# Blend with tokens on partitions, joined with the gate products, and routing tables built six blocks at a time

## What was changed

Blend turns o_t and x1 to tokens on partitions by transposes, two blocks of 128 tokens in a group, 18 groups, software-pipelined over the engines. Sums over channels come from ScalarE's accumulated output, the feature rows from t_hi and t_lo, which now outlive attention. The normalized rows are stored to xt from there, turned back for the gate products, and the top two are chosen; o_t holds the residual with tokens on partitions. The eight W1 pieces are split during blend. The gate stage keeps the eight W2 pieces, the ranks, and one-hot tables for six blocks in one instruction, in bfloat16, with the token's name in two halves. The tail adds the residual before the transposes, and x2 is gone.

```diff
-def blend_phase(nc, P, keep, f_hi, f_lo, o_t, den):
+def blend_phase(nc, P, w, keep, t_hi, t_lo, o_t, den, w1_hi, w1_lo, route):
+    PB = 2
+    GR = KB // PB
...
+            def rest(n):
+                pool.wait_ge(hi_cut, n + 1)
+                pool.tensor_tensor(w1_lo[:, n * 2 * HF:(n + 1) * 2 * HF], raw[n % 2][:, :], w1_hi[:, n * 2 * HF:(n + 1) * 2 * HF].bitcast(F32),
...
+            sum_f(0)
+            for n in range(128):
+                last = pool.memset(iota[:, n:n + 1], float(n))
+            last.then_inc(iota_done, 1)
+            for t in range(GR):
+                if t + 1 < GR:
+                    sum_f(t + 1)
+                if 1 <= t <= E:
+                    rest(t - 1)
...
+            turn_o(0)
+            for t in range(GR + 3):
+                if t + 1 < GR:
+                    turn_o(t + 1)
+                if t < GR:
+                    turn_x1(t)
+                if t >= 3:
+                    if t == 3:
+                        pe.wait_ge(gate_here, 32)
+                    gate(t - 3)
+                if 2 <= t < GR + 2:
+                    turn_out(t - 2)
...
+            def square(q):
+                for n in range(q * PB, q * PB + PB):
+                    act.wait_ge(m_done, n + 1)
+                    act.activation(waste[n % PB][:, :], m[n % MR], ACT.Square, accum_out=ss[:, n:n + 1]).then_inc(ss_done, 1)
...
+            def spread(q):
+                act.wait_ge(nm_done, q + 1)
+                for n in range(q * PB, q * PB + PB):
+                    act.activation(half(waste[n % PB][:, :]), blk(n), ACT.Square, bias=nm[:, n:n + 1], accum_out=vs[:, n:n + 1]).then_inc(var_done, 1)
...
+            for t in range(GR + 1):
+                if t < GR:
+                    square(t)
+                if t >= 1:
+                    add_up(t - 1)
+                if t < GR:
+                    invert(t)
+                if 1 <= t <= E:
+                    cut(t - 1)
+                if t >= 1:
+                    spread(t - 1)
...
+            for t in range(GR + 4):
+                if t < GR:
+                    mix(t)
+                if 1 <= t <= GR:
+                    add_unit(t - 1)
+                if 3 <= t < GR + 3:
+                    copy_out(t - 3)
+                if t < GR:
+                    guard(t)
+                if t >= 4:
+                    choose(t - 4)
+                if 1 <= t <= GR:
+                    center(t - 1)
+                if 2 <= t < GR + 2:
+                    norm(t - 2)
...
+def gate_phase(nc, P, w, keep, we, route):
...
+            for b in range(NH):
+                pe.wait_ge(r_done, b + 1)
+                pe.wait_ge(q_done, b + 1)
+                pe.wait_ge(l_done, b + 1)
...
+            cut(0)
+            cut(1)
+            cut(2)
+            act.wait_ge(step_done, 2)
...
+            for n in range(4, E):
                 cut(n)
...
+            act.wait_ge(row_done, 2)
+            for b in range(NH):
+                name_low(b)
...
-            for n in range(JC):
-                if n >= 2:
-                    dve.wait_ge(listed, n - 1)
-                dve.tensor_scalar(hot_r[n % 2][:, :], iota[:, :], rt[:, n:n + 1], None, ALU.is_equal).then_inc(hot_done, 1)
...
+            for b in range(NH):
+                c, j = divmod(b * NB_, KB)
+                at = slice(b * NB_, b * NB_ + NB_)
+                if b >= 2:
+                    dve.wait_ge(listed, b - 1)
...
+                dve.tensor_tensor(hot_r[b % 2][:, :, :], iota[:, :].unsqueeze(1).to_broadcast([128, NB_, 128]),
+                                  rt[:, at].unsqueeze(2).to_broadcast([128, NB_, 128]), ALU.is_equal).then_inc(r_done, 1)
...
             def join(t):
+                dve.wait_ge(y_here[t % TR], 32 * (t // TR + 1))
                 for a in range(BL):
...
+                    dve.scalar_tensor_tensor(v, v, we["v"][:, n, 0:1],
+                                             acc[:, :, n * 128:n * 128 + 128], ALU.mult, ALU.add).then_inc(first_done, 1)
```

More of the change, by code:

```diff
@@ L1475, in blend_phase @@
-        came = [s.sem(f"came{i}") for i in range(LN)]
-        gone = [s.sem(f"gone{i}") for i in range(LN)]
-        link = [s.sem(f"link{i}") for i in range(LN)]
+        ss, mx, lm, inv, sm, nm, vs, lv, rs = (s.sb(n, [128, KB]) for n in ("ss", "mx", "lm", "inv", "sm", "nm", "vs", "lv", "rs"))
+        mp = [s.sb(f"m{i}", [128, PB, C]) for i in range(MR // PB)]
+        m = [mp[i // PB][:, i % PB, :] for i in range(MR)]
+        raw = [s.sb(f"raw{i}", [128, 2 * HF]) for i in range(2)]
+        x1 = [s.sb(f"x1{i}", [128, 2, 128]) for i in range(XB)]
@@ new lines, in blend_phase @@
+        xo = [s.sb(f"xo{i}", [128, C]) for i in range(XB)]
+        xc = [s.sb(f"xc{i}", [128, PB * C]) for i in range(2)]
+        waste = [s.sb(f"waste{i}", [128, C]) for i in range(PB)]
+        ps_o, ps_x, ps_t = ([s.ps(f"{n}{i}", [128, 512]) for i in range(2)] for n in ("ps_o", "ps_x", "ps_t"))
+        ps_g = [s.ps(f"ps_g{i}", [128, 512]) for i in range(2)]
+        slot = lambda x, n: x[n // 2 % 2][:, n % 2 * C:n % 2 * C + C]
+        x1_here, stored = ([s.sem(f"{n}{i}") for i in range(XB)] for n in ("x1_here", "stored"))
@@ new lines, in blend_phase @@
+        raw_here = [s.sem(f"raw_here{i}") for i in range(2)]
+        gate_here, summed, iota_done = s.sem("gate_here"), s.sem("summed"), s.sem("iota_done")
+        o_full, x_full, t_full, g_full = (s.sem(n) for n in ("o_full", "x_full", "t_full", "g_full"))
+        f_done, m_done, ss_done, mx_done, lm_done, inv_done, x2_done = (
+            s.sem(n) for n in ("f_done", "m_done", "ss_done", "mx_done", "lm_done", "inv_done", "x2_done"))
+        mean_done, nm_done, var_done, lv_done, rs_done, out_done, c_done = (
+            s.sem(n) for n in ("mean_done", "nm_done", "var_done", "lv_done", "rs_done", "out_done", "c_done"))
@@ L1478, in blend_phase @@
+        lg_done, top_done, hi_cut, lo_cut = (s.sem(n) for n in ("lg_done", "top_done", "hi_cut", "lo_cut"))
         block = ctx.enter_context(nc.Block())
-        at = lambda x, i, ln: x[:, :, bass.ds(i * (LN * TT) + ln * TT, TT)]
-        both = lambda x: x.unsqueeze(1).to_broadcast([128, 2, TT])
-        BL = TT // 128
+        blk = lambda n: o_t[:, :, n * 128:n * 128 + 128]
+        half = lambda v: v.rearrange("p (h c) -> p h c", h=2)
+        part = lambda x, q: x[:, q * PB:q * PB + PB]
@@ L1483, in _ @@
+        lg, top, idx, iota, gw, gb = (route[n] for n in ("lg", "top", "idx", "iota", "gw", "gb"))
         @block.sync
         def _(sp):
[L1485 to L1494, removed]
@@ L1495, in _, with load_x1, weights @@
-            for ln in range(LN):
-                sp.wait_ge(gone[ln], 16 * (NTT // LN) + 16)
+            def load_x1(n):
+                if n >= XB:
+                    sp.wait_ge(x_full, n - XB + 1)
+                at = n % 3 * 128
+                sp.dma_start(x1[n % XB][:, :, :], P["x1"][n // 3][:, :, at:at + 128]).then_inc(x1_here[n % XB], 16)
+            def weights(n):
+                if n >= 2:
+                    sp.wait_ge(lo_cut, n - 1)
+                sp.dma_start(raw[n % 2][:, :].rearrange("p (h n) -> p h n", h=2), w["W1"][n].rearrange("(h p) n -> p h n", h=2)).then_inc(raw_here[n % 2], 16)
@@ new lines, in store @@
+            def store(n):
+                sp.wait_ge(out_done, n + 1)
+                sp.dma_start(P["xt"][1 + n * 128:1 + n * 128 + 128, :], xo[n % XB][:, :]).then_inc(stored[n % XB], 16)
+            for n in range(XB):
+                load_x1(n)
+            sp.dma_start(gw[:, :, :], w["gate_w"].rearrange("(h p) e -> p h e", h=2)).then_inc(gate_here, 16)
+            sp.dma_start(gb[:, :], w["gate_b"].partition_broadcast(128)).then_inc(gate_here, 16)
+            weights(0)
+            weights(1)
@@ new lines, in _, with sum_f @@
+            for t in range(GR + 2):
+                for a in range(PB):
+                    if PB * t + a + XB < KB:
+                        load_x1(PB * t + a + XB)
+                if 2 <= t + 1 < E:
+                    weights(t + 1)
+                if t >= 2:
+                    for a in range(PB):
+                        store(PB * (t - 2) + a)
+            for k in range(XB):
+                sp.wait_ge(stored[k], 16 * (KB // XB))
+        @block.gpsimd
+        def _(pool):
+            def sum_f(q):
+                at = slice(q * PB, q * PB + PB)
+                if q >= MR // PB:
+                    pool.wait_ge(x2_done, PB * q + PB - MR)
+                pool.tensor_tensor(mp[q % (MR // PB)][:, :, :], t_hi[:, at, :].bitcast(F32), t_lo[:, at, :].bitcast(F32), ALU.add).then_inc(f_done, 1)
+            def rest(n):
+                pool.wait_ge(hi_cut, n + 1)
+                pool.tensor_tensor(w1_lo[:, n * 2 * HF:(n + 1) * 2 * HF], raw[n % 2][:, :], w1_hi[:, n * 2 * HF:(n + 1) * 2 * HF].bitcast(F32),
+                                   ALU.subtract).then_inc(lo_cut, 1)
+            sum_f(0)
[7 more added lines that the diff above has]
```

(258 more changed lines are left out.)

166 lines of the change are left out of this document (58 added, 108 removed).

## What the kernel has to compute

```python
# x -> state-space layer (unchanged) -> t: 4608 tokens x 256 channels
def attn(feats):
    f = l2norm(feats)
    att = softmax(f @ f.T) @ f
    return l2norm(f * 0.8 + att * 0.2)
def ffn(xf):                                  # 8 experts, hidden 512
    probs = softmax(xf @ gate_w + gate_b)
    top2_vals, top2_idx = top_k(probs, 2)
    return sum over e of cw[:, e] * (gelu(xf @ W1[e] + b1[e]) @ W2[e] + b2[e])
t = t + attn(ln_t(t))
t = t + ffn(ln_t(t))
```

## Baseline

| what | before |
|---|---|
| median of three runs | 6022.8 us |
| profiled execution | 6025.21 us, span 6023.4 us |
| TensorE busy over the span | 5137.8 us (85%) |
| VectorE, ScalarE, GpSimd busy | 70%, 63%, 70% |
| blend, from 5303.0 to 5446.0 us of the span | 143.0 us |
| gate, 5446.0 to 5598.4 us | 152.4 us |
| expert tiles, 5598.4 to 5976.7 us | 378.3 us |
| tail of the expert stage, 5976.7 to 6023.4 us | 46.7 us |

### Profiler output for the unedited kernel

One profiled execution on the slowest core, in us unless ns is written; L12 is line 12 of the kernel. 1 busy time (PEld: TensorE's weight loads), 2 busy tenths in 40 slices (PEclk: granted clock), 3 DMA queues, 4 the chain that ended last, 5 costly groups with the idle time before them and its releaser, 6 DMA issues. The chain is left out here.

```text
span 6023.4 us, 82951 instructions
## 1 busy us (share of the span) xinstructions
PE 5137.8 (85%) x21636; PEld 3421.0 (57%) x21636; DVE 4228.5 (70%) x4057; ACT 3776.5 (63%) x8178; POOL 4237.6 (70%) x2702
## 2 busy tenths in 40 slices
PE   4776499999888898898988999967999999965997
PEld 2343255555555555555555555543578888834776
DVE  3677699999999999999999999977531111153333
ACT  2666588888888888888888888854522222222233
POOL 0477699999999998999999999975234444402343
PEclk8888599999999999999999999988999999985898
DMA  3677677777777777777777777766200000013213
GB/s 95 165 220 208 201 247 251 246 250 248 238 251 242 248 247 235 247 249 237 252 243 241 250 246 252 246 224 221 84 6 0 0 0 0 0 55 96 77 59 131
DMA packets 392142, 1054.79 MB, mean 175 GB/s; under 512 B 53134, under 2 KB 83887, under 8 KB 387584
## 3 DMA queue, kind: packets, MB, share of 16 engines
q1 hardware_dynamic: 377456, 1019.19, 52.8%
q0 software_dynamic: 7584, 20.72, 1.1%
q10 hardware_dynamic: 6640, 9.74, 0.4%
HBM read 873.95 MB, written 175.51 MB: 174 GB/s over the span
## 5 line engine op out<-in xcount | busy, mean ns | idle before, releaser
L909 POOL TENSOR_TENSOR scan_hc<-scan_h,scan_c_rep 128x768 f32<-128x768 f32 x1536 | 2751.4, 1827 | 231.6 <-PE scan_ps_y L740 182.4
L740 PE MATMUL scan_ps_y<-scan_hc,keep_ident 128*128 128x512 f32 (+1 forms) x6144 | 2217.1, 488 | 23.2 <-ACT scan_y L775 22.7
L874 DVE TENSOR_TENSOR_SCAN scan_h<-scan_da,scan_h,scan_ps_p 128x768 f32<-128x768 f32 x896 | 1568.7, 1796 | 0.0
L740 PEld LDWEIGHTS scan_ps_y<-scan_hc,keep_ident 128*128 128x128 f32 x6144 | 1066.8, 190 | 822.8 <-issue 738.1
L792 ACT ACTIVATE scan_warm<-scan_du_t 128x128 f32<-128x128 f32 x4608 | 1423.6, 388 | 37.2 <-PE scan_ps_p L731 31.5
L831 ACT ACTIVATE scan_da<-scan_dd,layer_a_neg 128x768 f32<-128x768 f32 x1344 | 1184.8, 922 | 4.2 <-issue 3.7
L1458 POOL TENSOR_TENSOR attn_e_lo<-attn_e,attn_e_hi 128x512 fp32r<-128x512 f32 x324 | 417.9, 1290 | 598.0 <-DVE attn_e_hi L1449 598.0
L731 PE MATMUL scan_ps_p<-keep_ident,scan_warm 128*128 128x128 f32 x4608 | 646.4, 277 | 224.1 <-DVE scan_h L874 223.1
L874 DVE TENSOR_TENSOR_SCAN scan_h<-scan_da,scan_ps_p 128x768 f32<-128x768 f32 x448 | 758.7, 1735 | 2.2 <-ACT scan_da L831 2.0
L731 PEld LDWEIGHTS scan_ps_p<-keep_ident,scan_warm 128*128 128x128 f32 x4608 | 531.4, 141 | 373.7 <-issue 146.1
L853 DVE TENSOR_TENSOR scan_ps_p<-scan_ps_p,scan_dd 128x768 f32<-128x768 f32 x576 | 547.5, 950 | 194.5 <-PE scan_ps_p L723 193.7
(11 more groups left out here) (328 smaller groups left out, 6971.6 us busy)
## 6 DMA issues: line engine op xcount, KB each, us to landing
scan_c_rep<-bc_dram SPq DMA_DIRECT2D x1536, 384.0 KB, 4.2
scan_dd<-dd_dram SPq DMA_DIRECT2D x96, 768.0 KB, 5.7
scan_b_rep<-bc_dram SPq DMA_DIRECT2D x192, 384.0 KB, 4.8
dd_dram<-delta_de SPq DMA_DIRECT2D x96, 384.0 KB, 2.6
dd_dram<-delta_du SPq DMA_DIRECT2D x96, 384.0 KB, 3.2
y_dram<-scan_y SPq DMA_DIRECT2D x96, 384.0 KB, 4.5
mid_nat<-y_dram SPq DMA_DIRECT2D x48, 384.0 KB, 5.4
delta_img<-xn_dram SPq DMA_DIRECT2D x16, 576.0 KB, 8.6
```

The costliest lines, as they stand in the source:

```text
L740: mm = pe.matmul(ps_y[:, lo:hi], keep["ident"][:, :], hc[t % HR][:, lo:hi], start=n == 0, stop=n == N - 1)
L874: dve.tensor_tensor_scan(view(h[n]), view(x), view(y), start, ALU.mult, ALU.add).then_inc(scan_done, 1)
L909: pool.tensor_tensor(hc[t % HR][:, :], h[t % N][:, :], c_rep[t % CR][:, :], ALU.mult).then_inc(hc_done, 1)
```

## Forecast, written ahead of the run

Blend was taken as a chain of waits, routing as bound first by one order of work, then VectorE, with TensorE at a low clock. 6022.8 - 94 (routing) - 23 (blend) + 2 (tail) = 5908 us, range 5880 to 5940.

## On the chip

The edit saved 2.2% of the run time.

The changed kernel takes 5887.13 us, the median of four runs from 5879.69 to 5900.11, against 6020.03 us for the kernel before, now over four runs. The ratio is 0.9776 (95% interval 0.9763 to 0.9788), 132.9 us less.

The account below looks back on a forecast made before the run.

Parts of the forecast that it names:

- Routing, 94 us less: Routing stage: 33 us for the pieces, 22 and 3 us more give 58 us, 94 less than before.
- 43.6 us wait for the counts: Old routing: VectorE waits because TensorE's token-row transposes stand ahead of the counts, their ScalarE copies behind sixteen weight pieces.
- eight weight pieces would take about 33 us: Routing, ScalarE: eight pieces left, about 33 us with the first load; each table's second half waits for them.
- batches of six blocks would cost 2.15 us: Routing's one-hot loop: twelve batches at 2.15 us each, 26 us; two fit before the splitting ends.
- Blend, 120 us forecast: Blend stage: 95 us for 18 groups, plus 8 and 17 us, gives 120 us, 23 less.
- 5.3 us a group for the coupling: Blend: time taken for each of 18 groups of two blocks with the engines coupled, 95 us in all.
- 8 us for the W1 pieces: Blend: 8 us added to the groups' 95 us for the W1 pieces.
- 17 us to fill and drain: Blend: 17 us added to the groups' 95 us to fill and drain.
- 5.1 us a group: Blend, TensorE: 12 transposes and 8 gate passes a group at 0.25 us each, 5.1 us.
- 4.2 us (ScalarE) and 4.0 (VectorE): Blend, per group: ScalarE's six passes near 0.5 us and four small ones, 4.2 us; VectorE about 4.0.
- The tail, 2 us more: Tail: the join trades ScalarE work for VectorE work, but transfers bind it; 2 us more.
- The way to slower: Blend: in-order engines run groups' chains one after another, some 14 us each; 252 + 58, 6038 us; slower 0.02.

## Looking back

### Why the prediction was right, and where it was too cautious

The prediction was 5908 us with a range of 5880 to 5940, and 5887.1 us was measured. The direction and the routing stage held; the size of the gain in blend was wrong by a factor of two (23 us forecast, 49.0 measured). That the median stayed inside the range was partly luck. Over the four last stages the traces before and after differ by 143.5 us, and 6022.8 less that is 5879, just below the range, as the profiled execution was (5879.7 us); the medians differ by 132.9 only.

**The main cause.** The gain came from a blend stage whose groups overlap on four engines. It became shorter itself, 143.0 to 94.0 us, while it took over the gate products, the choice of experts, the token rows and half of the weight splitting; routing without them fell from 152.4 to 57.2 us. With the same work in the same stages, but every engine finishing one group before the next, blend took 216.2 us and the kernel 6005.9 us in its one run: of a gain of 133 us only about 23 were left.

**Routing, 94 us less: right, 95.2 measured.** The prediction had said that the 43.6 us wait for the counts was an order of work, that eight weight pieces would take about 33 us and hold the second halves of the tables, and that batches of six blocks would cost 2.15 us (its own factors, 1716 elements at 1.24 ns, give 2.13). The wait fell to 1.55 us. The last of the eight pieces ended 31.4 us after the start of the stage, and the tables waited for it. A batch took 1.99 us. From the end of that piece the loop took another 22.2 us and the lists 3.6, so the sum of 33, 22 and 3 us held term by term.

With the W1 pieces put back into routing it was 29.3 us longer, and the sixteen pieces followed one another at 3.66 us (3.69 in the old kernel). With tables for one block at a time the two stages took 18.5 us more. In the old kernel with the transposes moved behind the counts and nothing else, routing was 28.2 us shorter: so much can be had by order alone, and the rest of the 95 us came with the work taken out of the stage or done in batches.

One small step of it missed: the ranks take 16.6 us where they took 9.9. They now run beside the weight splitting on GpSimd, and in the old kernel with the transposes moved, where they did so too, they took 17.0 us. That lies behind the wait for the pieces and cost little.

**Blend, 120 us forecast, 94.0 measured: the terms were mis-sized.** The step that failed was "5.3 us a group for the coupling, 8 us for the W1 pieces, 17 us to fill and drain". From the fourth to the eighteenth group the mean was 4.42 us, so 18 groups take 79.6 us and not 95. The W1 pieces are in that already: with them out of blend the whole stage was 3.2 us shorter, not 8. Filling and draining took the other 14.4 us.

The largest miss is the first, and it came from TensorE. Its 5.1 us a group was the fullest engine's sum, and 5.3 stands just above it. The prediction took TensorE to be at a low clock in both stages, and its 0.25 us for one instruction came from the old routing stage (0.51 granted, the 1.2 GHz level); the old blend, though, had 0.77. The new blend got 0.69 on average, between the two levels, and an instruction took 0.18 us (65.69 us for 360), 3.65 us a group. Without the overlap the same instructions ran at 0.50 and took 0.24 us each. A slice of blend at 0.66 had VectorE as full as one at 0.99, so TensorE did not set the pace. The other engines did, whose sums had been put at 4.2 us (ScalarE) and 4.0 (VectorE): with the pieces ScalarE is busy 9.81 of 10 us at 4.5 us a group, without them VectorE is, 9.93 of 10 at 4.3. Coupling was not free either. In the groups without pieces one VectorE instruction takes 0.86 us instead of 0.17 while GpSimd is busy, so by estimate VectorE's own work is 3.6 us of the 4.3 and the other 0.7 are a loss, more than the 0.2 that the 5.3 had allowed.

**The tail, 2 us more: 0.6 measured.** It moves 300 GB/s with the DMA engines 86% busy, where it moved 304 at 88%. That fits a tail bound by its transfers, in which a swap between ScalarE and VectorE does not show; no run tried it.

**The way to slower did not come.** It had been that the engines would run the groups' chains one after another at 14 us. The kernel without the stagger shows that chain: 11.54 us a group, not 14. Even so blend and routing took 273.2 us together, less than the 295.4 of before, so this way to slower had been priced too high. The stagger is what keeps the chain off the clock.

### What to carry to other kernels

Before moving work out of a stage, ask what fills the gaps of the stage that receives it: eight weight pieces, a ScalarE pass of 1.04 us each, cost blend 3.2 us, and left out of routing they were worth 29.3. The software pipeline of this kernel, whose offsets leave the waits a step behind, ran at the busy time of its fullest engine (9.81 and 9.93 of 10 us), which held some 0.7 us a group of lengthened instructions. So price each engine's sum with rows of a stage at a like granted clock, and price the chain without the offsets too, to know what they carry. A wait in front of a short chain may be only an order of work, and moving one loop shows how much of it is.

### What the hardware showed

Some VectorE instructions lasted until GpSimd's had ended. In the changed kernel, VectorE's timeline has two tiny operations of over 2 us, and one on 36 elements of 4.57 us:

```profile
5301.35 4.57 DVE L1699 TENSOR_SCALAR blend_den_w<-blend_den_inv 128x36 f32<-128x36 f32 x1
...
5350.25 0.85 DVE L1669 TENSOR_SCALAR blend_mx<-blend_ss 128x2 f32<-128x2 f32 x1
...
5400.49 2.24 DVE L1869 TENSOR_TENSOR gate_part<-gate_row,gate_part 128x1 f32<-128x1 f32 x1
5402.65 2.41 DVE L1870 TENSOR_SCALAR gate_spare<-gate_spare,gate_row 128x79 f32<-128x79 f32 x1
```

GpSimd's timeline beside it:

```profile
5300.39 1.27 POOL L1534 TENSOR_TENSOR blend_m<-t_hi,t_lo 128x512 f32<-128x512 f32 x1 [3.39 <-POOLq L1383]
5301.60 4.28 POOL L1543 MEMSET keep_iota<- 128x1 f32 x128
...
5349.81 1.27 POOL L1534 TENSOR_TENSOR blend_m<-t_hi,t_lo 128x512 f32<-128x512 f32 x1 [2.31 <-DVE keep_o_t L1659]
...
5399.77 5.24 POOL L1792 TENSOR_TENSOR keep_w_lo<-gate_raw,keep_w_hi 128x1024 fp32r<-128x1024 f32 x2 [3.06 <-ACT keep_w_hi L1821]
```

The ends agree: 5301.35 + 4.57 = 5305.92 against 5305.88 for the memsets, 5350.25 + 0.85 = 5351.10 against 5351.08, and 5402.65 + 2.41 = 5405.06 against 5405.01. The first case began while GpSimd's sum of 1.27 us ran, and sat through the 128 short memsets behind it as well. In blend, VectorE's two-element guard takes about 0.86 us instead of 0.17 in the seven groups where GpSimd's sum falls beside it. As VectorE is the fullest engine there, these 0.7 us should count, while in routing most of it lies behind the wait for the pieces. That the pairs of ends are cause and effect, and what blend would gain without them, was not tried by a run.

The Trainium skill has, on the page "SBUF — State Buffer", section "Who interferes with whom", that VectorE and GpSimd share a pair of ports: VectorE contends for it in its two-port modes, and with two SBUF inputs against a GpSimd instruction that reads SBUF, and the one that issues later is blocked for the other's whole instruction. By that rule, the trace agrees: the delays end within 0.05 us of GpSimd's instructions. The wait of 4.57 us is longer than one instruction, as it ran through the rest of the sum and all the memsets.
